# A 32-row corner of the triangular inverse transposed on VectorE, the dense layer's first chunk multiplied pass by pass, and eight zero products per delta group in place of twelve

### What is the reference?

```python
q = short_conv(h @ Wq); k = short_conv(h @ Wk); v = short_conv(h @ Wv)
q, k = l2norm(q), l2norm(k)
# per head and token
S = S * exp(g_t)
delta = (v_t - k_t @ S) * beta_t
S = S + outer(k_t, delta)
o_t = (q_t * scale) @ S
...
h2 = x + rmsnorm_gated(o) @ Wo
ff = rmsnorm(h2)
out = h2 + silu(ff @ W1) * (ff @ W3) @ W2
```

### What does the change do?

Three things change. In the delta groups TensorE's eight 64x64 transposes ahead of the last level (`l_turn`) and ScalarE's two copies of them into `top_Z` go away; VectorE instead transposes, after the last masked copy, the only 32x32 block per matrix that this copy has filled, straight into `Z`, and the product of level 64 reads `Z`. Of the zero products in groups that are not the last, `l_y` of level 4 has 2 for 3, `t_state` 3 for 4, `t_zrest` 3 for 5. In the dense layer the 8 zero products and the wait for the low part of x ahead of chunk 0 go away, and chunk 0 goes pass by pass, waiting for each part only ahead of the pass that needs it; the 4 zero products at the layer's start stay. `router` is set for the other feed-forward layers, so these keep their form.

```diff
--- before.py
+++ after.py
@@ -466,6 +466,22 @@
             def make_gu(j):
                 if j >= GUS:
                     pe.wait_ge(made, j - GUS + 1)
+                if split and not router and j == 0:
+                    for n, (a, b) in enumerate(PASSES):
+                        if n == 0:
+                            pe.wait_ge(x_hi, 1)
+                            pe.wait_ge(gu_hi, 1)
+                        if n == 1:
+                            pe.wait_ge(x_lo, 1)
+                        if n == 2:
+                            pe.wait_ge(gu_lo, 1)
+                        for g in range(2):
+                            for k in range(KC):
+                                last = pe.matmul(gu[:, 0, g, :], part_of(0, a)[:, g * KC + k], x_part[b][:, k, :],
+                                                 start=n == 0 and g == 0 and k == 0, stop=n == len(PASSES) - 1 and k == KC - 1,
+                                                 skip_group_check=True)
+                    last.then_inc(gu_ready, 1)
+                    return
                 if split:
                     pe.wait_ge(gu_lo, j + 1)
                     products = [(part_of(j, a), x_part[b]) for a, b in PASSES]
@@ -511,9 +527,9 @@
                         last = pe.matmul(logits[:, n, :], core.xT[:, k, n * P:(n + 1) * P], w_router[:, k, :],
                                          start=k == 0, stop=k == KC - 1)
                 last.then_inc(logits_ready, 1)
-            if warm:
-                core.keep_busy(pe, idle, 4 if router else 8)
-            if split:
+            if warm and router:
+                core.keep_busy(pe, idle, 4)
+            if split and router:
                 pe.wait_ge(x_lo, 1)
             for j in range(EARLY):
                 make_gu(j)
@@ -1502,7 +1518,6 @@
     two = lambda name, shape: [sb(f"{name}{e}", shape) for e in range(2)]
     AT, PT, ZT = three("AT", [P, NV, P]), three("PT", [P, NV, P]), two("ZT", [P, NV, P])
     own_ZT, Z = two("own_ZT", [P, NV, HALF]), two("Z", [P, NV, HALF])
-    top_Z = sb("top_Z", [HALF, NV, HALF])
     X = sb("X", [P, NV, HALF])
     write = sb("write", [P, NV, DV])
     k_tail = two("k_tail", [P, GH, DK])
@@ -1515,7 +1530,7 @@
     names = ("const_in w_in w_hi w_lo wg_hi wg_lo x_hi x_lo wg_in wo_in filled chain proj_ready tap_ready conv0_ready conv_ready tanh_ready act_ready tr_ready "
              "square_ready ve_ready inv_ready val_ready unit_ready back_ready qT_ready kT_ready gate_ready gtanh_ready "
              "gate_done table_ready late_ready decay_ready kk_ready kq_ready AT_ready PT_ready x_ready xs_ready "
-             "y_ready zt_ready zr_ready z_ready topz_ready top_ready diag_ready reset zt0_ready zv_ready k_tail_ready write0_ready s_ready state_ready ks_ready "
+             "y_ready zt_ready z_ready topz_ready top_ready diag_ready reset zt0_ready zv_ready k_tail_ready write0_ready s_ready state_ready ks_ready "
              "rest_ready zrest_ready write1_ready o_ready o_sb osq_ready ove_ready oinv_ready "
              "gated_ready yt_ready yt_sb out_ready out_added").split()
     s = {n: st.sem(n) for n in names}
@@ -1693,7 +1708,7 @@
                 core.keep_busy(pe, T[:, 0], 5 if lv == 1 else 4)
             if 0 < g < NG - 1 and lv == 1:
                 pe.wait_ge(s["conv0_ready"], g + 2)
-                core.keep_busy(pe, A[:, 0], 3)
+                core.keep_busy(pe, A[:, 0], 2)
             if g == NG - 1 and lv:
                 core.keep_busy(pe, A[:, 0], 2)
             for q in range(2):
@@ -1704,20 +1719,13 @@
                                          start=True, stop=True)
                 last.then_inc(s["y_ready"], 1)
 
-        def l_turn(g):
-            for q in range(2):
-                pe.wait_ge(s["zt_ready"], lower(g, LAST - 1, q))
-                for n in half(q):
-                    last = pe.transpose(halves(q)[low_rows, n % GH, :], own_ZT[g % 2][low_rows, n, :], core.ident[low_rows, low_rows])
-                last.then_inc(s["zr_ready"], 1)
-
         def l_x_top(g):
             if g == NG - 1:
                 core.keep_busy(pe, A[:, 0], 4)
             for q in range(2):
                 pe.wait_ge(s["topz_ready"], top(g, q))
                 for n in half(q):
-                    last = pe.matmul(halves(q)[high_rows, n % GH, :], AT[g % 3][low_rows, n, high_rows], top_Z[:, n, :],
+                    last = pe.matmul(halves(q)[high_rows, n % GH, :], AT[g % 3][low_rows, n, high_rows], Z[g % 2][low_rows, n, :],
                                      start=True, stop=True)
                 last.then_inc(s["x_ready"], 1)
 
@@ -1751,7 +1759,7 @@
             if g:
                 pe.wait_ge(s["out_added"], g)
             if g < NG - 1:
-                core.keep_busy(pe, T[:, 0], 4)
+                core.keep_busy(pe, T[:, 0], 3)
             at("write0_ready", g)
             at("k_tail_ready", g)
             for m in range(GH):
@@ -1774,7 +1782,7 @@
             if g < NG - 2:
                 pe.wait_ge(s["conv0_ready"], g + 3)
             if g < NG - 1:
-                core.keep_busy(pe, A[:, 0], 5)
+                core.keep_busy(pe, A[:, 0], 3)
             at("rest_ready", g)
             for m in range(GH):
                 last = pe.matmul(part(0, m), ZT[g % 2][:, GH + m, :], rest[:, m, :], start=True, stop=True)
@@ -1847,8 +1855,6 @@
                     a_back(i + 1)
                 if lv == 4 and a_too:
                     a_kk(i + 1)
-                if l_too and lv == LAST - 1:
-                    l_turn(i)
             if i == NG - 1:
                 t_zv(i)
             if i + 2 < NG:
@@ -1923,12 +1929,6 @@
                 act.wait_ge(s["x_ready"], level(g, lv, q))
                 act.copy(pairs(X[:, four(q), :], m, 0), packed(quarters(q), m)).then_inc(s["xs_ready"], 1)
 
-        def l_z_top(g):
-
-            for q in range(2):
-                act.wait_ge(s["zr_ready"], top(g, q))
-                act.copy(top_Z[:, four(q), :], halves(q)[low_rows]).then_inc(s["topz_ready"], 1)
-
         def l_x_top(g):
 
             for q in range(2):
@@ -1969,8 +1969,6 @@
 
         def one_round(i, l_too, t_too, a_too):
             for lv in range(NL):
-                if l_too and lv == LAST:
-                    l_z_top(i)
                 if a_too:
                     if lv == 0 and i + 1:
                         p_tap(i + 1, 0)
@@ -2170,9 +2168,12 @@
                 dve.wait_ge(s["y_ready"], level(g, lv, q))
                 dve.copy_predicated(pairs(own[:, four(q), :], m, 1), packed(mask_of(1 + lv, GH), m),
                                     packed(quarters(q), m)).then_inc(s["zt_ready"], 1)
+                dve.wait_ge(s["zt_ready"], lower(g, lv, q))
                 if lv < LAST - 1:
-                    dve.wait_ge(s["zt_ready"], lower(g, lv, q))
                     dve.transpose(Z[g % 2][:, four(q), :], own[:, four(q), :]).then_inc(s["z_ready"], 1)
+                else:
+                    dve.transpose(Z[g % 2][HALF // 2:HALF, four(q), 0:HALF // 2],
+                                  own[0:HALF // 2, four(q), HALF // 2:HALF]).then_inc(s["topz_ready"], 1)
 
         def t_write0(g):
             at("zv_ready", g)
```

### Where does the old version spend its time?

The page is one execution under the profiler, slowest core; times in us unless marked ns, Lnnn a source line. Parts: engine busy times, 40 slices in busy tenths (PEclk is TensorE's granted clock), DMA queues, the critical chain, the costliest instruction groups (busy, mean ns, idle before and its releaser), DMA issues. The chain is left out here.

```text
span 831.0 us, 18468 instructions; the slowest of 8 cores (822.8 to 831.0 us)
## 1 busy us (share of the span) xinstructions
PE 767.6 (92%) x7448; PEld 622.3 (75%) x7496; DVE 543.5 (65%) x1334; ACT 364.8 (44%) x806; POOL 112.9 (14%) x98
## 2 busy tenths in 40 slices
PE   8988997889999999999999998879889999979997
PEld 4868994566888888888888865644469999847685
DVE  3758995867686868686777543555368888756433
ACT  3627662343544444444444331522146667545221
POOL 1000001552232323231312000000000000010000
PEclk9999999999999999999999999999999999999999
DMA  1017643011010101010100000320146665210593
GB/s 48 2 42 173 169 108 78 26 56 60 2 59 21 59 21 60 20 60 21 61 20 2 21 2 20 114 63 0 32 153 173 191 187 178 73 54 1 136 257 105
DMA packets 54558, 60.83 MB, mean 73 GB/s; under 512 B 8533, under 2 KB 43978, under 8 KB 54346
## 3 DMA queue, kind: packets, MB, share of 16 engines
q1 hardware_dynamic: 54474, 59.66, 24.9%
HBM read 59.51 MB, written 0.13 MB: 72 GB/s over the span
## 5 line engine op out<-in xcount | busy, mean ns | idle before, releaser
L98 PE MATMUL psum<-blank 128*128 128x512 bf16 x626 | 162.0, 393 | 26.0 <-DVE b_ve L226 9.9
L98 PEld LDWEIGHTS psum<-blank 128*128 128x128 bf16 x668 | 60.9, 101 | 94.0 <-issue 25.2
L269 POOL TENSOR_TENSOR b_rstd<-b_ve,minus_half 128x2 f32<-128x2 f32 (+1 forms) x14 | 9.5, 679 | 412.8 <-DVE b_ve L226 412.8
L480 PE MATMUL psum<-m_x_h,m_w_h 128*128 128x256 f32 x308 | 63.0, 286 | 1.1 <-DVE m_w_l L571 1.1
L480 PE MATMUL psum<-m_x_l,m_w_h 128*128 128x256 f32 x308 | 62.0, 283 | 0.0
L480 PE MATMUL psum<-m_x_h,m_w_l 128*128 128x256 f32 x308 | 62.0, 283 | 0.0
L2099 DVE SCALAR_TENSOR_TENSOR dh_conv<-psum,dh_w,dh_conv 128x255 f32<-128x255 f32 (+2 forms) x144 | 59.3, 472 | 3.9 <-ACT dh_conv L1886 3.3
L555 ACT ACTIVATE m_silu<-psum 128x256 f32<-128x256 f32 (+1 forms) x104 | 36.2, 355 | 39.5 <-PE psum L480 39.3
L480 PEld LDWEIGHTS psum<-m_x_h,m_w_h 128*128 128x128 f32 x308 | 48.0, 192 | 2.3 <-DVE m_x_l L639 1.2
L498 PE MATMUL psum<-m_w_h 128*128 128x256 f32 (+1 forms) x170 | 45.3, 296 | 3.8 <-DVE m_w_l L657 3.3
L480 PEld LDWEIGHTS psum<-m_x_l,m_w_h 128*128 128x128 f32 x308 | 48.0, 192 | 0.0
(11 more groups left out here) (428 smaller groups left out, 1755.9 us busy)
## 6 DMA issues: line engine op xcount, KB each, us to landing
m_w<-in_ffn SPq DMA_DIRECT2D x50, 384.0 KB, 3.2
m_w_all<-in_ffn SPq DMA_DIRECT2D x50, 256.0 KB, 4.7
dh_w<-in_w_head SPq DMA_DIRECT2D x8, 780.0 KB, 5.5
m_w_down<-in_ffn SPq DMA_DIRECT2D x38, 128.0 KB, 4.3
dh_w_gate<-in_w_gatehead SPq DMA_DIRECT2D x8, 384.0 KB, 6.0
dh_w_out<-in_w_ohead SPq DMA_DIRECT2D x8, 384.0 KB, 3.1
df_w<-in_ffn SPq DMA_DIRECT2D x6, 384.0 KB, 8.2
m_w_down<-in_ffn SPq DMA_DIRECT2D x32, 64.0 KB, 4.0
```

Source lines behind the costliest of these rows:

```text
L98: pe.matmul(bank, self.blank[:, 0:P], self.blank[:], start=True, stop=True)
L269: pool.tensor_tensor(rstd[:, 0, :], ve[:, 0, :], core.minus_half[:, 0:nt], ALU.pow).then_inc(pow_out, 1)
L480: last = pe.matmul(gu[:, j % GUS, g, :], a[:, g * KC + k], b[:, k, :], start=n == 0 and k == 0, stop=n == len(products) - 1 and k == KC - 1)
```

### How long did it take before?

| | before |
|---|---|
| median of 3 runs | 833.16 us (830.81 to 833.53) |
| profiled execution, its own time | 833.09 us |
| its span, slowest core (core 2) | 831.0 us (cores 822.8 to 831.0) |
| mean granted TensorE clock of the cores | 0.982 to 0.993 |
| PE busy | 767.6 us (92%) |
| DVE busy | 543.5 us (65%) |
| ACT busy | 364.8 us (44%) |

### What was expected?

The prediction took the limit in the delta groups to pass between TensorE and VectorE; 6.0 + 0.5 + 0 + 1.1 = 7.6 us off 833.16 gave 825.5 us, range 822 to 830.

### Did it help?

The kernel now needs 1.1% less time.

The changed kernel takes 823.78 us (median of 4 runs, 823.02 to 824.51), the kernel before beside it 833.35 us. The ratio is 0.9887, 95% interval 0.9867 to 0.9907: 9.4 us faster, 7.7 to 11.1 us by the interval. The prediction was 825.5 us, in a range of 822 to 830. Some executions of these kernels are several per cent longer (up to 904.5 us for the kernel before), with a lower granted clock on one half of the chip; the ratios compare only executions without this.

The account below looks back on a forecast made before the run.

Parts of the forecast that it names:

- the corner: Delta groups, turn ahead of the level-64 product: that product starts 0.86 us earlier a round, 6.0 us over seven rounds.
- about 0.5: Saving at the turn ahead of the level-64 product in the last delta group, in us.
- That VectorE had room: Delta groups, ahead of level 64: VectorE idles, so its two small transposes finish well before the kk products end.
- The zero products: Delta groups around level 4: 27 go, 5.8 us of PE, but VectorE is packed; 0 to 1 us, likeliest 0.
- The dense layer: Start of the dense layer: with four zero products real work begins near 528.4, chunk 0 ends about 1.1 us earlier.
- The other side: Around level 4: longer TensorE gaps lower the granted clock in each group, time near 842 us; slower given 0.05.

### Why was the prediction right in size and where a step of it failed?

**The main cause is the corner,** VectorE's two transposes of 32x32 blocks in place of TensorE's eight transposes and ScalarE's copies ahead of the level-64 product. With this part alone the kernel took 827.52 us, a ratio of 0.9927 (0.9900 to 0.9954), 6.1 us of the 9.4 us. The profile shows it without the spread of the runs: a middle round of the delta groups fell from 41.00 to 40.14 us, and all groups together from 383.3 to 376.7 us. From the level-64 product at 334.15 us the timeline of core 1 before lists no gap of TensorE until 369.30 us, through the projections, the output product and the next round's first levels, and VectorE waits 4.17 us for that output product. So time saved ahead of that run shifts everything behind it.

**The size of the corner.** The prediction took 0.86 us a round, from the start of the transposes to the start of the product behind them. It measured 0.86 us. Keeping TensorE's transposes but not the wait for ScalarE's copy gave a round of 40.71 us; so 0.57 us is TensorE's work and 0.29 us the wait. For the last group "about 0.5" was said, and it was 0.67 us. There four zero products already covered the wait, and only TensorE's work was saved.

**That VectorE had room.** The prediction said that its two small transposes would be done well before the kk products ended. They take 0.30 us each and end at 329.4 us on core 1, the kk products at about 330.9 us; VectorE idled 1.64 us behind them. That held.

**The zero products.** The prediction gave 0 to 1 us for the 27 that go, likeliest 0, against 5.8 us if all counted, because VectorE is packed with convolution steps around them. With the smaller counts alone a middle round took 40.93 us, 0.07 us fewer, and the time did not move measurably (ratio 0.9995, 0.9971 to 1.0019). The mechanism was right and the term too small: rounds 2 to 7 together lost 1.0 us, all groups 1.3 us in one execution each. The 0.64 us of the seventh round are more than half of the 1.0 us. There the last group has no successor whose convolutions fill VectorE, TensorE sets the pace, and three products at 0.215 us count in full. The prediction counted by kind of instruction over all rounds and did not look at that round.

**The dense layer: the step that failed.** The prediction gave 1.1 us, by the profiled core: twelve zero products at half clock, work started early, chunk 0 done early, all behind it moved. That was a fair reading of that core, core 2, and the wrong one for the others. It was the only one of eight whose zero products ran at half pace, 4.44 us for the twelve with a granted clock of 0.50 from 528 to 530 us, the lower level of 1.2 GHz, behind 2.09 us in which TensorE was idle; on the other seven they took 2.75 us at a granted clock of 1.00, and the first real product started mostly 0.5 us, not 2.1 us, after the weights' low part was ready. And the end of chunk 0 is what the layer waits for on two cores only: the first silu waited for TensorE 1.17 us on core 2 and 0.55 us on core 5. On the other six the silu is behind ScalarE's table load, this behind its cast of chunk 2's weights, and that waits for DMA. With this part alone the first real product started about 1.1 us earlier on most cores, but the first silu moved by 0.28 us in the mean (8.82 to 8.54 us), no more than it moves between executions. Over all profiled executions with the old form the stretch from the dense layer's rstd to that of the layer behind is 26.1 us in the mean of 40 cores, with the new form, in two runs, 25.9 us in the mean of 16. Taking this part back out of the changed kernel gave a ratio of 0.9891 instead of 0.9887, no measurable difference. Putting ScalarE's cast of chunk 2 behind the first silu would test this account on the six cores; no run did.

**The sum.** Predicted: 6.5 (corner) + 0 (zero products) + 1.1 (dense layer) = 7.6 us. In the mean of the cores: 7.1 us in the delta groups, of which the corner alone gives 6.6 us and the zero products alone 1.3 us, and 0.2 to 0.3 us in the dense layer. The corner was right; that the sum came out near, 7.3 us in the mean of the cores, is in part luck, by two errors that cancel, 1.0 to 1.3 us too few for the zero products and about 0.8 us too many for the dense layer. Rounds 2 to 7, which the marks give to a few hundredths of a microsecond, add up: 5.0 us by the corner alone and 1.0 us by the zero products alone, against 5.9 us together (236.25 to 230.33 us); in the seventh round 0.67 + 0.64 against 1.32 us. All groups do not add as well (7.9 against 7.1 us), for the stretch ahead of the first mark differs between executions: three kernels with the same delta groups, the changed one and two that differ from it in the dense layer only, took 376.2, 375.6 and 375.9 us.

**The other side.** The feared fall of the granted clock, for which 842 us was named without a sum, didn't come. With four products fewer per group it stayed at 1.00 in the groups on all eight cores; the new waits are short, 0.33 us ahead of the transposes. The page "TensorE: Matmul & The Clock Gate" of the Trainium skill (Part 1: The HAM clock gate) lets the clock fall when the array has been idle; no run here showed it fall in the groups.

**What stays open.** The metric fell by 9.4 us (7.7 to 11.1), the mean of the cores by 7.3 us. The 2 us between them are in how far the slowest core lies above the mean, and the dense layer is the suspect. Changed alone it gave a ratio of 0.9973 (0.9954 to 0.9992), about 2 us, but only 0.7 us in the mean of the cores; taken back out of the changed kernel it cost 0.3 us by the ratios and 1.85 us by the medians, which the intervals do not tell apart. Over all compared executions on record the time lies 6.7 us above the mean of its cores' spans with the old form of the dense layer (61 executions) and 5.4 us with the new one (17), a difference of 1.3 us, 0.7 to 1.9 by the spread of the executions. That fits a form that helps above all a core that is late, as core 2 was, but it was read afterwards from different kernels together, and the cause is not shown.

### What carries over to other kernels?

A product or a filler taken away counts only in the rounds in which its engine sets the pace, and a software pipeline has rounds of several kinds: price the last rounds, whose overlapping work has run out, apart from the steady ones. Before a row of one core carries a term, look at the same row on the others, and follow the chain on to the next engine that must act: here the early product waited in PSUM, on six cores of eight, for a silu that waited for weights. Where a small transpose sits between two dependent products, an idle engine that writes straight into the operand saves both the work and the way through PSUM and back.

### What did the runs show of the hardware?

The landing of the dense layer's weights differs by microseconds between cores of one execution: ScalarE's last cast ahead of the first silu ended 5.4 to 8.2 us after the layer's rstd in the kernel before, and 5.5 to 8.5 us in the changed one. Issuing only three of the six loads first did not narrow it (6.0 to 8.8 us). The page "DMA: Bandwidth & Descriptors" of the Trainium skill (Queues, rings and completion order) says that each DMA engine consumes the descriptors of a ring in order; no run here keeps later loads apart from earlier ones, for in that run they were still under way together, and the cause of the spread was not looked for further.

A small load spreads as widely: the 1 KB of the dense layer's normalisation weights took 2.0 to 5.3 us from issue to landing on the cores of one execution of the kernel before. On the core with 5.3 us it held ScalarE, and TensorE idled 2.09 us and then had a granted clock of 0.50. Yet 2.5 us of idle time at the same place on a core of the kernel with TensorE's transposes kept left the twelve zero products at 2.75 us, so the length of the gap alone does not say whether the clock falls.
